# A mixture-of-experts stage: its second product from split fp32r parts to plain fp32

## The chip, the core and the metric

The kernel runs on one core of a Trainium2 chip. The core has a matrix engine (TensorE, PE in the profile, with its weight loads shown apart as PEld), VectorE (DVE), ScalarE (ACT), GpSimd (POOL) and SyncE (SP), which run side by side and wait for each other by semaphores. The metric is the device time of one execution in microseconds, as a median over several runs. TensorE accumulates in PSUM; all other tiles named here lie in SBUF unless said.

## What is computed

Two graph layers over 12,500 nodes with 200,000 edges come first (gather, weighted segment sum, dense products, batch norm). Then every node goes through two of eight experts. Only this last stage is touched by the change:

```python
xn = (x - mu) * rsqrt(var + EPS) * gamma + beta
top_vals, top_idx = top_k(xn @ Wr + br, 2)          # 2 of 8 experts for each node
w = softmax(top_vals)
...
h   = gelu(xn @ W1[e] + b1[e])                      # 256 -> 512
y_e = h @ W2[e] + b2[e]                             # 512 -> 256
y   = y + y_e * w_full[..., e, None]
out = x + y
```

Everything is fp32.

## The kernel before

The program is a row of phases with a barrier of all engines after each: planning, the input projection, the two graph layers, then the routing phase (`route_tokens`) and the experts' phase (`run_experts`). The graph layers take most of the time, and the change doesn't touch them.

**Routing phase.** It finishes the second graph layer's batch norm and residual in 14 groups of 7 x 128 nodes, chooses the experts, and scatters each pair (node, weight) by 196 indirect DMAs of POOL (L1568) into a table in DRAM that is sorted by expert. Meanwhile SP loads the eight experts' weights, `w1` and `w2`, each 128 x 1024 for one expert in SBUF. At its end ACT and DVE split `w2` in two parts whose sum is the full value: for each expert, ACT writes `w2_high`, `w2` rounded to the type fp32r (L1483), and the same once more into PSUM (L1486); DVE subtracts that from `w2` in place (L1739), which leaves `w2_low`. Behind the eight subtractions DVE counts each expert's tiles and writes the lists (`tile_slot`, `tile_expert`, `tile_after`) that steer the next phase, up to L1773.

**Experts' phase.** It works on 105 tiles of 256 pairs (node, expert), in order of expert; the last few are padding. A hardware loop runs 13 times over 8 tiles, and one tile is left. Each engine has its own program for tile s, in this order:

- PE: four transposes of the gathered rows of tile s+2 (`turn_rows`, L1910); the first product of tile s+1 (`first_product`, L1925), eight fp32 matmuls with 128 x 128 of `w1` as the stationary operand and 256 columns of the transposed rows as the moving one; the second product of tile s (`second_product`, L1938).
- ACT: scales the transposed rows into `xT` (L1970), takes Gelu of tile s+1 from PSUM back to the same place in PSUM (L1978, four of 128 x 256), weighs tile s's result (L1986).
- DVE: copies the expert's `w1` into a tile buffer (L2014), splits Gelu's output of tile s+1 into `hT_high` (a rounding copy, L2024) and `hT_low` (the rest, L2026), two of each, and adds the second bias (L2034) to tile s.
- POOL: scatters tile s's results into the output with addition (L1884, two indirect DMAs), gathers the rows of tile s+5 (L1867, two).
- SP: lets POOL pass when the scatters that must come first have landed (L1850 to L1852), and loads the table for tile s+6 (L1842).

The second product has eight places (two halves of 128 pairs, four blocks of 128 hidden channels), and in each three matmuls of the split parts: high by high, high by low, low by high. Its stationary operand is 128 x 128 of `hT`, its moving one 256 columns of `w2` at an offset that a register holds, since it depends on the expert:

```python
parts = ((hT_high, w2_high), (hT_high, w2_low), (hT_low, w2_high))
for h in range(H):
    for hg in range(HG):
        for n, (rows_part, w_part) in enumerate(parts):
            last = pe.matmul(ps_2[:, q, h, :], rows_part[:, q, hg, h * P:(h + 1) * P],
                             w_part[:, bass.ds(e * (HG * C) + hg * C, C)], ...)
```

The order on each engine is written out by hand, and nothing reorders it. All buffers between the engines are double, so that the second product of tile s needs what ACT and DVE made while PE worked on the tile before.

Of the kernel before, what the change touches and what calls it, by code (L numbers as in the profile page):

```python
# [17 lines left out]
F32R = mybir.dt.float32r  # L18
# [5 lines left out]
P = 128  # L24
# [65 lines left out]
W1_AT, W2_HIGH_AT, W2_AT = 0, WEIGHT_WORDS, 2 * WEIGHT_WORDS  # L90
# [1190 lines left out]
def route_tokens(nc, d, t):  # L1281


    with phase(nc, "rt") as (sb, ps, sem, ctx):
# [88 lines left out]
        s_kept = sem("s_kept")  # L1373
        s_high = sem("s_high")
        s_low = sem("s_low")
        high_again = ps_y[:].rearrange("p b k c -> p (b k c)").rearrange("p (u w) -> p u w", u=2)
        assert BANKS * 2 * C == 2 * EXPERT_WORDS
# [7 lines left out]
        def _(sp):  # L1385
# [33 lines left out]
            sp.wait_ge(biases, 32)  # L1419

        @block.scalar
        def _(act):
# [56 lines left out]
            act.wait_ge(s_x1, N * BANKS)  # L1479
            for e in range(E):  # L1480
                act.wait_ge(weights[e], 32)
                a, b = e * EXPERT_WORDS, (e + 1) * EXPERT_WORDS
                act.activation(t["ffn_w2_high"][:, a:b], t["ffn_w2"][:, a:b], ACT.Copy).then_inc(s_kept, 1)  # L1483
                if e >= 2:
                    act.wait_ge(s_low, e - 1)
                act.activation(high_again[:, e % 2, :].bitcast(F32R), t["ffn_w2"][:, a:b], ACT.Copy  # L1486
                               ).then_inc(s_high, 1)
            act.wait_ge(s_kept, E)
# [88 lines left out]
        def _(dve):  # L1577
# [156 lines left out]
            for e in range(E):  # L1734
                dve.wait_ge(s_high, e + 1)
                a, b = e * EXPERT_WORDS, (e + 1) * EXPERT_WORDS
                full = t["ffn_w2"][:, a:b]
                dve.wait_ge(s_kept, e + 1)
                dve.tensor_tensor(full.bitcast(F32R), full, high_again[:, e % 2, :], ALU.subtract).then_inc(s_low, 1)  # L1739
            dve.wait_ge(s_low, E)  # L1740
# [49 lines left out]
def run_experts(nc, d, t):  # L1790
# [3 lines left out]
    with phase(nc, "ffn") as (sb, ps, sem, ctx):  # L1794
        E, H = EXPERTS, TILE // P
        w1, w2_high, b1T, b2 = (t[f"ffn_{n}"] for n in ("w1", "w2_high", "b1T", "b2"))
        w2_low = t["ffn_w2"][:].bitcast(F32R)
# [4 lines left out]
        hT_high = sb("hT_high", [P, 2, HG, TILE], F32R)  # L1802
        hT_low = sb("hT_low", [P, 2, HG, TILE], F32R)
# [13 lines left out]
        s_hT_high = sem("s_hT_high")  # L1817
        s_hT_low = sem("s_hT_low")
# [82 lines left out]
        def _(pe):  # L1901
# [15 lines left out]
            def first_product(s, q):  # L1917
                pe.wait_ge(s_xT, s * CG + CG)
                pe.wait_ge(s_w1_tile, s + 1)

                if not isinstance(s, int) or s > 1:
                    pe.wait_ge(s_hT_low, s * 2)
# [36 lines left out]
        def _(act):  # L1959
            act.sem_inc(s_result, 2 * H)  # L1960
            act.preload_act_table(ACT.Gelu)
# [40 lines left out]
        def _(dve):  # L2002
            dve.sem_inc(s_hT_low, 2)
# [13 lines left out]
            def split_hidden(s, q):  # L2017
                for half in range(2):
                    a, b = half * 2, half * 2 + 2
                    dve.wait_ge(s_hidden, s * HG + b)  # L2020

                    if half == 0 and (not isinstance(s, int) or s > 1):
                        dve.wait_ge(s_two, s)
                    dve.tensor_copy(hT_high[:, q, a:b, :], ps_1[:, q, a:b, :]).then_inc(s_hT_high, 1)  # L2024
                    dve.wait_ge(s_hT_high, s * 2 + half + 1)
# [14 lines left out]
            split_hidden(0, 0)  # L2040

            def tile(i, s, k):
                if not isinstance(s, int):
                    take_weight(s + 2, k % 2)
                    split_hidden(s + 1, (k + 1) % 2)
# [15 lines left out]
def kernel_program(nc, d):  # L2061
    with ExitStack() as ctx:
# [55 lines left out]
        for name, first, dt in (("w1", W1_AT, F32), ("w2_high", W2_HIGH_AT, F32R), ("w2", W2_AT, F32)):  # L2118
# [52 lines left out]
```

## Time and profile before

| | us |
|---|---|
| median of 3 runs | 5175.49 (5174.47 to 5176.74) |
| the profiled execution | 5171.31 |
| its span, first to last instruction | 5169.6 |
| mean granted TensorE clock | 0.768 of 2.4 GHz |
| experts' phase, from the first table load to the end | about 4430 to 5170 |
| one tile in the steady loop | 6.76 |

The profile is one execution. In its picture of 40 slices, one of which is 129 us, the experts' phase is the last six digits of each row. Durations of a matmul are modelled: they reach past the start of the next one, so what a stream of matmuls costs is read from the distance of their starts or ends, or from the chain of waits, which cuts the overlap away.

### The profile page before, as it was taken

Reading aid. Unit: us, or ns where it says so; the run is one execution under the profiler, and the core shown is the slowest. Engines: PE = TensorE matmul, PEld = TensorE weight load, DVE = VectorE, ACT = ScalarE, POOL = GpSimd, SP = SyncE. Lnnn points to the kernel's source line nnn. Section 1 sums busy time; section 2 is a strip of 40 time slices with the busy share of each in tenths; the row PEclk is TensorE's granted clock in tenths of the full one; section 3 lists DMA queues with packets and bytes.
Section 4 is the critical chain, followed back from the end, with each engine's and each line's share of the span. In section 5 each row is a group of like instructions: output and inputs, shape, how many; then the busy total and the mean of one; then the engine's idle time right before and its main releaser. Section 6 shows DMA issues by size and latency. Waiting matters only on the chain. (4 is left out here: it accounts for less than half of the span.)

```text
span 5169.6 us, 125636 instructions
## 1 busy us (share of the span) xinstructions
PE 3813.9 (74%) x20036; PEld 3392.9 (66%) x20037; DVE 3151.2 (61%) x9295; ACT 834.6 (16%) x1874; POOL 3724.7 (72%) x3766
## 2 busy tenths in 40 slices
PE   7677777777777776677777777777777466699998
PEld 6566666666666665566666666666666366699998
DVE  7555555555556566655555555555555687566665
ACT  4100000000000001500000000000000365344444
POOL 3577777777777776577777777777777357688787
PEclk9777777777777777867777777777777655899999
DMA  6433333333333333234333333333333287344444
GB/s 190 121 109 110 110 109 109 109 110 109 109 109 109 109 110 93 103 110 110 110 109 109 109 109 110 109 109 109 109 110 109 70 197 163 51 77 78 77 78 75
DMA packets 371981, 559.26 MB, mean 108 GB/s; under 512 B 137057, under 2 KB 266753, under 8 KB 371778
## 3 DMA queue, kind: packets, MB, share of 16 engines
q0 software_dynamic: 190848, 449.23, 33.0%
q1 hardware_dynamic: 141090, 87.80, 7.2%
q10 hardware_dynamic: 39968, 21.44, 1.7%
q14 instruction: 53, 0.43, 0.0%
q8 instruction: 22, 0.36, 0.0%
HBM read 477.60 MB, written 80.47 MB: 108 GB/s over the span
## 5 line engine op out<-in xcount | busy, mean ns | idle before, releaser
L858 POOL DMA_INDIRECT c_messages<-h,c_indices x2996 | 2839.1, 948 | 937.9 <-issue 876.5
L905 PE MATMUL c_partial<-c_onehot,c_messages 128*128 128x128 f32 x12504 | 2542.3, 363 | 1065.7 <-DMA c_messages<-h,c_indices 552.6
L905 PEld LDWEIGHTS c_partial<-c_onehot,c_messages 128*128 128x128 f32 x12504 | 2202.6, 261 | 1396.9 <-DVE c_onehot L923 762.8
L956 DVE TENSOR_TENSOR sums<-sums,c_partial 128x256 f32 x3126 | 1316.2, 421 | 1546.1 <-PE c_partial L905 1457.3
L923 DVE TENSOR_SCALAR c_onehot<-iota,edge_dst,edge_w 128x128 f32<-128x128 f32 x3136 | 1138.0, 363 | 0.1
L844 ACT ACTIVATE sums<-c_z,columns 128x192 f32 x256 | 93.8, 417 | 3667.1 <-DVE z_stats L930 2990.3
L1884 POOL DMA_INDIRECT out<-ffn_result,ffn_table x210 | 335.7, 1599 | 87.0 <-issue 37.9
L1925 PE MATMUL ffn_ps<-ffn_xT,ffn_w_tile 128*128 128x256 f32 x1680 | 382.4, 381 | 0.0
L1925 PEld LDWEIGHTS ffn_ps<-ffn_xT,ffn_w_tile 128*128 128x128 f32 x1680 | 312.8, 191 | 38.6
L1867 POOL DMA_INDIRECT ffn_rows<-tokens,ffn_table x218 | 240.6, 1104 | 67.9 <-issue 62.5
L1568 POOL DMA_INDIRECT table<-rt_entry,rt_slot x196 | 187.9, 959 | 103.8 <-issue 55.6
L1938 PE MATMUL ffn_ps<-ffn_w_high,ffn_hT_high 128*128 x840 | 257.0, 306 | 0.0
L2024 DVE CAST ffn_hT_high<-ffn_ps 128x512 fp32r<-128x512 f32 x210 | 145.1, 691 | 180.2 <-ACT ffn_ps L1978 177.3
L1938 PE MATMUL ffn_ps<-ffn_w_high,ffn_hT_low 128*128 x840 | 237.1, 282 | 0.0
L1938 PE MATMUL ffn_ps<-ffn_w,ffn_hT_high 128*128 x840 | 237.0, 282 | 0.0
L884 PE MATMUL c_z<-sums,w 128*128 x1024 | 210.0, 353 | 0.0
L884 PEld LDWEIGHTS c_z<-sums,w 128*128 128x128 f32 x1024 | 190.9, 218 | 0.0
L1978 ACT ACTIVATE ffn_ps<-ffn_ps,ffn_b1T 128x256 f32<-128x256 f32 x420 | 169.8, 444 | 66.9 <-PE ffn_ps L1925 66.9
L1938 PEld LDWEIGHTS ffn_ps<-ffn_w_high,ffn_hT_high 128*128 128x128 f32 x840 | 160.2, 191 | 2.7
L1938 PEld LDWEIGHTS ffn_ps<-ffn_w,ffn_hT_high 128*128 128x128 f32 x840 | 160.2, 191 | 2.7
L1938 PEld LDWEIGHTS ffn_ps<-ffn_w_high,ffn_hT_low 128*128 128x128 f32 x840 | 160.2, 191 | 0.0
L2026 DVE TENSOR_TENSOR ffn_hT_low<-ffn_ps,ffn_hT_high 128x512 fp32r<-128x512 f32 x210 | 145.2, 691 | 7.2
(189 smaller groups left out, 2508.6 us busy)
## 6 DMA issues: line engine op xcount, KB each, us to landing
c_messages<-h ACTq DMA_DIRECT2D x8320, 1.0 KB
c_messages<-h SPq DMA_DIRECT2D x8320, 1.0 KB
c_messages<-h,c_indices POOLq DMA_INDIRECT x2996
x<-in_x SPq DMA_DIRECT2D x28, 896.0 KB, 6.4
h<-pi_h ACTq DMA_DIRECT2D x14, 896.0 KB
out<-rt_x SPq DMA_DIRECT2D x14, 896.0 KB
tokens<-rt_tokens SPq DMA_DIRECT2D x14, 896.0 KB
h<-ph_h SPq DMA_DIRECT2D x24, 512.0 KB
```

The costliest lines, as they stand in the source:

```text
L858: pool.indirect_dma_start(messages[:, k, :], None, source, bass.IndirectOffsetOnAxis(ap=indices[:, k:k + 1], axis=0)).then_inc(s_message[k ...
L884: last = pe.matmul(z[:, co, :], t["w2"][:, k, co * P:(co + 1) * P], sums[:, k, bass.ds(chunk * Z_COLS, Z_COLS)], start=(k == 0), stop=(k = ...
L905: last = pe.matmul(partial[:, k % TURN_BANKS, g * P:(g + 1) * P], messages[:, slot, g * P:(g + 1) * P], onehot[:, k % TURN_ONEHOTS, :], st ...
L923: return dve.tensor_scalar(onehot[:, slot, :], t["iota"][:], t["edge_dst"][:, bass.ds(step, 1)], t["edge_w"][:, bass.ds(step, 1)], ALU.is_ ...
L956: dve.tensor_tensor(where, where, partial[:, k % TURN_BANKS, 0:C].rearrange("p (g n) -> p g n", g=CG), ALU.add).then_inc(s_added, 1)
L1568: pool.indirect_dma_start(d["table"], bass.IndirectOffsetOnAxis(ap=slot[:, b, c, j:j + 1], axis=0), entry[:, b, c, j, :], None).then_inc(s ...
L1867: pool.indirect_dma_start(rows[:, row_slot, h, :], None, d["tokens"], bass.IndirectOffsetOnAxis(ap=table[:, k, h, 0:1], axis=0)).then_inc( ...
L1884: pool.indirect_dma_start(d["out"], bass.IndirectOffsetOnAxis(ap=table[:, k, h, 0:1], axis=0), result[:, k % 2, h, :], None, compute_op=AL ...
L1925: last = pe.matmul(ps_1[:, q, hg, :], w1_tile[:, q, g * HIDDEN + hg * P:g * HIDDEN + (hg + 1) * P], xT[:, q, g * TILE:(g + 1) * TILE], sta ...
L1938: last = pe.matmul(ps_2[:, q, h, :], rows_part[:, q, hg, h * P:(h + 1) * P], w_part[:, bass.ds(e * (HG * C) + hg * C, C)], start=(hg == 0 ...
L1978: act.activation(ps_1[:, q, hg, :], ps_1[:, q, hg, :], ACT.Gelu, bias=b1T[:, bass.ds(e * HG + hg, 1)]).then_inc(s_hidden, 1)
L2026: dve.tensor_tensor(hT_low[:, q, a:b, :], ps_1[:, q, a:b, :], hT_high[:, q, a:b, :].bitcast(F32), ALU.subtract).then_inc(s_hT_low, 1)
```

## The change

The second product takes plain fp32 operands: one matmul in each of the eight places, `hT` by `w2`, where there were three of split parts. So nothing has to be split. ACT's Gelu writes its result straight to an fp32 tile `hT` in SBUF; DVE's `split_hidden` is gone from the loop; in the routing phase ACT's two copies and DVE's subtraction of each expert's `w2` are gone. Semaphores follow: PE waits for ACT's Gelu (`s_hidden`) where it waited for DVE's split (`s_hT_low`); ACT waits, ahead of a tile's Gelu, until the second product that read this half of `hT` two tiles ago is done (`s_two`), as DVE did; SP waits at the end of the routing phase for the weights' loads, as ACT did.

```diff
@@ route_tokens, end of ACT's program
-            act.wait_ge(s_x1, N * BANKS)
-            for e in range(E):
-                act.wait_ge(weights[e], 32)
-                a, b = e * EXPERT_WORDS, (e + 1) * EXPERT_WORDS
-                act.activation(t["ffn_w2_high"][:, a:b], t["ffn_w2"][:, a:b], ACT.Copy).then_inc(s_kept, 1)
...
-                act.activation(high_again[:, e % 2, :].bitcast(F32R), t["ffn_w2"][:, a:b], ACT.Copy
-                               ).then_inc(s_high, 1)
@@ route_tokens, DVE ahead of the tile lists
-            for e in range(E):
...
-                dve.tensor_tensor(full.bitcast(F32R), full, high_again[:, e % 2, :], ALU.subtract).then_inc(s_low, 1)
-            dve.wait_ge(s_low, E)
@@ run_experts, PE
             def second_product(s, q, e):
-                pe.wait_ge(s_hT_low, s * 2 + 4)
+                pe.wait_ge(s_hidden, s * HG + 2 * HG)
                 pe.wait_ge(s_yb, s + 1)
-                parts = ((hT_high, w2_high), (hT_high, w2_low), (hT_low, w2_high))
                 for h in range(H):
                     for hg in range(HG):
-                        for n, (rows_part, w_part) in enumerate(parts):
-                            last = pe.matmul(ps_2[:, q, h, :], rows_part[:, q, hg, h * P:(h + 1) * P],
-                                             w_part[:, bass.ds(e * (HG * C) + hg * C, C)],
-                                             start=(hg == 0 and n == 0), stop=(hg == HG - 1 and n == 2))
+                        last = pe.matmul(ps_2[:, q, h, :], hT[:, q, hg, h * P:(h + 1) * P],
+                                         w2[:, bass.ds(e * (HG * C) + hg * C, C)],
+                                         start=(hg == 0), stop=(hg == HG - 1))
@@ run_experts, ACT
             def activate(s, q):
                 e = act.value_load(t["tile_expert"][0:1, bass.ds(s, 1)], min_val=0, max_val=E - 1)
+                if not isinstance(s, int) or s > 1:
+                    gate(act, s_two, s, passed)
...
-                    act.activation(ps_1[:, q, hg, :], ps_1[:, q, hg, :], ACT.Gelu,
+                    act.activation(hT[:, q, hg, :], ps_1[:, q, hg, :], ACT.Gelu,
@@ run_experts, DVE
-            def split_hidden(s, q):
...
-                    dve.tensor_copy(hT_high[:, q, a:b, :], ps_1[:, q, a:b, :]).then_inc(s_hT_high, 1)
...
-                    dve.tensor_tensor(hT_low[:, q, a:b, :], ps_1[:, q, a:b, :], hT_high[:, q, a:b, :].bitcast(F32),
-                                      ALU.subtract).then_inc(s_hT_low, 1)
@@ route_tokens, end of SP's program
             sp.wait_ge(biases, 32)
+            for e in range(E):
+                sp.wait_ge(weights[e], 32)
```

On PE, in the loop over the tiles, the second product of a tile before the change, from the first product on (`ffn_w2_high_7954` and `ffn_w2_7955` are the two parts of the second weights; an ISA row is a register's or semaphore's instruction):

```order
L1925 MATMUL ffn_ps_1<-ffn_xT,ffn_w1_tile 128x256 x8
L1932 ISA
L1938 ISA
L1938 MATMUL ffn_ps_2<-ffn_w2_high_7954,ffn_hT_high 128x256
L1938 REGISTER_ALU
L1938 MATMUL ffn_ps_2<-ffn_w2_7955,ffn_hT_high 128x256
L1938 MATMUL ffn_ps_2<-ffn_w2_high_7954,ffn_hT_low 128x256
L1938 ISA
```

The same place in the changed program:

```order
L1900 MATMUL ffn_ps_1<-ffn_xT,ffn_w1_tile 128x256 x8
L1907 REGISTER_ALU
L1911 ISA
L1911 MATMUL ffn_ps_2<-ffn_w2_7954,ffn_hT 128x256
L1911 ISA
L1911 MATMUL ffn_ps_2<-ffn_w2_7954,ffn_hT 128x256
L1911 ISA
L1911 MATMUL ffn_ps_2<-ffn_w2_7954,ffn_hT 128x256
L1911 ISA
L1911 MATMUL ffn_ps_2<-ffn_w2_7954,ffn_hT 128x256 x5
```

The three matmuls stood there eight times in each tile; now it is eight single ones, of the first product's shape, with fewer register instructions between them.

On DVE, at the end of the routing phase, between the last choice of experts and the tile lists, before the change:

```order
L1716 CAST rt_slot<-rt_slot_f 128x14
L1733 COPY chosen_by<-rt_before_tile 128x8
L1739 TENSOR_TENSOR ffn_w2_7955<-ffn_w2_7955,rt_ps_y 128x1024 x8
L1742 COPY ffn_b1T<-rt_ps_c 128x32
L1745 TENSOR_SCALAR rt_counts<-rt_ps_l 128x8
```

And in the changed program:

```order
L1702 CAST rt_slot<-rt_slot_f 128x14
L1719 COPY chosen_by<-rt_before_tile 128x8
L1721 COPY ffn_b1T<-rt_ps_c 128x32
L1724 TENSOR_SCALAR rt_counts<-rt_ps_l 128x8
```

The eight subtractions are gone from between the copy of the counts and the tile lists, which move up behind it.

## Rows read from the trace of the kernel before

**Rows 1.** The page: busy time by engine, then the granted TensorE clock in 40 slices.
```profile
PE 3813.9 (74%) x20036; PEld 3392.9 (66%) x20037; DVE 3151.2 (61%) x9295; ACT 834.6 (16%) x1874; POOL 3724.7 (72%) x3766
PEclk9777777777777777867777777777777655899999
```

**Rows 2.** Windows: 101 whole tiles of the loop; length, busy time by engine, granted clock.
```profile
core 0: us, PE busy (x) PEld busy (x) DVE busy (x) ACT busy (x) POOL busy (x), PEclk, DMA share, GB/s
4460.22:5142.98 682.76, 682.76 (x4446) 641.05 (x4445) 417.57 (x606) 336.31 (x808) 547.87 (x405) 1.00 0.49 78
```

**Rows 3.** Groups of the same 101 tiles: count, busy us, mean ns, idle before.
```profile
L1925 PE MATMUL ffn_ps<-ffn_xT,ffn_w_tile 128*128 128x256 f32 x1616 | 365.5, 379 | 0.0
L1925 PEld LDWEIGHTS ffn_ps<-ffn_xT,ffn_w_tile 128*128 128x128 f32 x1616 | 299.2, 190 | 36.5
L1938 PE MATMUL ffn_ps<-ffn_w_high,ffn_hT_high 128*128 x808 | 247.3, 306 | 0.0
L1938 PEld LDWEIGHTS ffn_ps<-ffn_w_high,ffn_hT_low 128*128 128x128 f32 x808 | 154.1, 191 | 0.0
L2026 DVE TENSOR_TENSOR ffn_hT_low<-ffn_ps,ffn_hT_high 128x512 fp32r<-128x512 f32 x202 | 139.7, 691 | 6.9
L2024 DVE CAST ffn_hT_high<-ffn_ps 128x512 fp32r<-128x512 f32 x202 | 139.6, 691 | 162.6 <-ACT ffn_ps L1978 159.7
L1910 PE MATMUL ffn_ps_x<-ident,ffn_rows 128*128 128x128 f32 x404 | 60.5, 272 | 0.0
```

**Rows 4.** The chain of waits, first tiles of the loop: start us, us, what.
```profile
4441.02 5.83 PE ffn_ps L1925 x16
...
4450.75 2.87 PE ffn_ps L1938 x24
4453.62 0.44 PE ffn_ps_x L1910 x4
4454.06 3.46 PE ffn_ps L1925 x16
```

**Rows 5.** Timeline of the input projection, eight fp32 matmuls of one tile pair.
```profile
103.34 1.89 PE L589 MATMUL pi_product<-first_w,pi_xnT 128*128 128x256 f32 x8
```

**Rows 6.** What POOL waited for between 4460 and 5150 us: total, times, longest.
```profile
POOL ffn_rows L1867 <- issue: 58.8, 193, 0.3
POOL out L1884 <- issue: 36.6, 118, 0.9
```

**Rows 7.** Timeline of the routing phase's end: last subtractions, last list, last table scatter.
```profile
4391.52 3.53 DVE L1739 TENSOR_TENSOR ffn_w<-ffn_w,rt_ps_y 128x1024 fp32r<-128x1024 f32 x3
4403.29 1.22 DVE L1739 TENSOR_TENSOR ffn_w<-ffn_w,rt_ps_y 128x1024 fp32r<-128x1024 f32 x1 [0.67 <-ACT rt_ps_y L1486]
4420.49 0.21 DVE L1773 TENSOR_SCALAR tile_after<-rt_after_i 1x113 int32<-1x113 int32 x1
4416.53 0.96 POOL L1568 DMA_INDIRECT table<-rt_entry,rt_slot  x1 [0.30 <-issue]
```

**Rows 8.** The barrier behind it, line 114: instruction, count, duration ns, first and last start.
```profile
L114 POOLq DRAIN  x1: 8071/8071/8071, 4420.4 to 4420.4; - x1
L114 POOLq DRAIN  x1: 3005/3005/3005, 5165.1 to 5165.1; - x1
```

**Rows 9.** Groups between 4350 and 4470 us, the copies on ACT.
```profile
L1483 ACT ACTIVATE ffn_w_high<-ffn_w 128x1024 fp32r<-128x1024 f32 x8 | 8.3, 1040 | 0.0
```

**Rows 10.** The chain of waits from the second product of the third tile from last.
```profile
5140.28 2.88 PE ffn_ps L1938 x24
...
5145.44 0.46 POOL out L1884
...
5147.37 3.71 DMA out<-ffn_result,ffn_table
...
5152.94 0.46 POOL out L1884
...
5161.36 1.58 POOL out L1884
```

More of the change, by code:

```diff
@@ L17 @@
 F32 = mybir.dt.float32
-F32R = mybir.dt.float32r
 BF16 = mybir.dt.bfloat16
@@ L89 @@
 assert EXPERT_WORDS == HG * C
-W1_AT, W2_HIGH_AT, W2_AT = 0, WEIGHT_WORDS, 2 * WEIGHT_WORDS
+W1_AT, W2_AT = 0, 2 * WEIGHT_WORDS
 assert W2_AT + WEIGHT_WORDS <= CG * (NODES_PAD + P) and WEIGHT_WORDS <= NODES_PAD < W2_AT
@@ L1372, in route_tokens @@
         s_b1T = sem("s_b1T")
[L1373 to L1377, printed above, removed]
         biases, *weights = t["ffn_loaded"]
@@ L1478, in _ @@
             ratio_of(N - 1)
-            act.wait_ge(s_x1, N * BANKS)
-            for e in range(E):
-                act.wait_ge(weights[e], 32)
-                a, b = e * EXPERT_WORDS, (e + 1) * EXPERT_WORDS
-                act.activation(t["ffn_w2_high"][:, a:b], t["ffn_w2"][:, a:b], ACT.Copy).then_inc(s_kept, 1)
-                if e >= 2:
-                    act.wait_ge(s_low, e - 1)
-                act.activation(high_again[:, e % 2, :].bitcast(F32R), t["ffn_w2"][:, a:b], ACT.Copy
-                               ).then_inc(s_high, 1)
-            act.wait_ge(s_kept, E)
         @block.tensor
@@ L1733, in _ @@
             dve.tensor_copy(t["chosen_by"][:], before_tile[:, G, :]).then_inc(s_const2, 1)
-            for e in range(E):
[L1735 to L1738, printed above, removed]
-                dve.tensor_tensor(full.bitcast(F32R), full, high_again[:, e % 2, :], ALU.subtract).then_inc(s_low, 1)
-            dve.wait_ge(s_low, E)
             dve.wait_ge(s_b1T, 1)
@@ L1795, in run_experts @@
         E, H = EXPERTS, TILE // P
-        w1, w2_high, b1T, b2 = (t[f"ffn_{n}"] for n in ("w1", "w2_high", "b1T", "b2"))
-        w2_low = t["ffn_w2"][:].bitcast(F32R)
+        w1, w2, b1T, b2 = (t[f"ffn_{n}"] for n in ("w1", "w2", "b1T", "b2"))
         table = sb("table", [P, TABLES, H, 2], I32)
@@ L1801, in run_experts @@
         w1_tile = sb("w1_tile", [P, 2, CG * HIDDEN], F32)
-        hT_high = sb("hT_high", [P, 2, HG, TILE], F32R)
-        hT_low = sb("hT_low", [P, 2, HG, TILE], F32R)
+        hT = sb("hT", [P, 2, HG, TILE], F32)
         yb = sb("yb", [P, 2, H, C], F32)
@@ L1816, in run_experts @@
         s_hidden = sem("s_hidden")
-        s_hT_high = sem("s_hT_high")
-        s_hT_low = sem("s_hT_low")
         s_two = sem("s_two")
@@ L1921, in first_product @@
                 if not isinstance(s, int) or s > 1:
-                    pe.wait_ge(s_hT_low, s * 2)
+                    pe.wait_ge(s_hidden, s * HG)
                 for hg in range(HG):
@@ L1960, in _ @@
             act.sem_inc(s_result, 2 * H)
+            act.sem_inc(s_hidden, HG)
             act.preload_act_table(ACT.Gelu)
@@ L2002, in _ @@
         def _(dve):
-            dve.sem_inc(s_hT_low, 2)
             dve.sem_inc(s_yb, 2)
@@ L2015, in take_weight @@
                                 ).then_inc(s_w1_tile, 1)
-            def split_hidden(s, q):
[L2018 to L2023, printed above, removed]
-                    dve.tensor_copy(hT_high[:, q, a:b, :], ps_1[:, q, a:b, :]).then_inc(s_hT_high, 1)
-                    dve.wait_ge(s_hT_high, s * 2 + half + 1)
-                    dve.tensor_tensor(hT_low[:, q, a:b, :], ps_1[:, q, a:b, :], hT_high[:, q, a:b, :].bitcast(F32),
-                                      ALU.subtract).then_inc(s_hT_low, 1)
             def bias_two(s, q):
@@ L2039, in _ @@
             take_weight(1, 1)
-            split_hidden(0, 0)
             def tile(i, s, k):
@@ L2044, in tile @@
                     take_weight(s + 2, k % 2)
-                    split_hidden(s + 1, (k + 1) % 2)
                 bias_two(s, k % 2)
@@ L2117, in kernel_program @@
             normalize_sums(nc, d, t, "c2")
-        for name, first, dt in (("w1", W1_AT, F32), ("w2_high", W2_HIGH_AT, F32R), ("w2", W2_AT, F32)):
+        for name, first, dt in (("w1", W1_AT, F32), ("w2", W2_AT, F32)):
             t[f"ffn_{name}"] = nc.alloc_sbuf_tensor_at(f"ffn_{name}", [P, WEIGHT_WORDS], dt, offset=sums_at + first * 4)
```

## The prediction

> **What bounds the kernel now.** Start with the page: over the whole span PE is busy 74% and POOL 72%, which says little, since these are averages over unlike phases; the clock row tells that the last five slices, the experts' loop, run at 0.9 or more of the full clock and the graph layers don't [rows 1]. So read the loop by itself. The window over 101 whole tiles is 682.76 us long, PE is busy for all of it, and the granted clock is 1.00, which is 2.4 GHz [rows 2]. A tile takes 682.76 / 101 = 6.76 us. The groups of the same stretch show no idle time ahead of PE's matmuls [rows 3]. A PE that is never idle can hide a wait under modelled ends, so look at the chain of waits too: it runs from PE line to PE line with no other engine between, 0.44 us for four transposes, 3.46 us for the first product, 2.87 us for the second [rows 4]. They add up to 6.77 us, which is the tile. In the loop TensorE's own streaming is the bound, and what PE gains or loses in a tile, the kernel gains or loses about a hundred times.
>
> The others have room. POOL is nearest: 547.87 us busy [rows 2] and about 95 us of its own issue [rows 6], 643 us for 101 tiles or 6.4 us each. DVE has 417.57 / 101 = 4.1 us, ACT 336.31 / 101 = 3.3 us [rows 2].
>
> **The second product.** Removed are 24 matmuls of split parts in each tile, at 2.87 us [rows 4], which is 0.120 us each. Added are eight plain fp32 matmuls with 128 x 128 stationary and 256 columns moving. The profile of before has that shape: the first product is eight such matmuls in the program and 16 instructions in the trace (1616 in 101 tiles [rows 3]), and takes 3.46 us [rows 4], 0.216 us an instruction and 0.432 us a matmul. It has weights as the stationary operand and data as the moving one, the new product the other way round. The input projection has it that way round (first_w moving): eight instructions take 1.89 us, of which the last has its full duration of 0.38 us (as in rows 3), so seven steps take 1.51 us, again 0.216 each [rows 5]. So I take 3.46 us for the new second product. A plain fp32 matmul costs 3.6 of the split ones (0.432 / 0.120), and it replaces only three. The difference is 3.46 - 2.87 = **+0.59 us a tile**.
>
> A page of the Trainium skill puts this at nearly the same price from the other side. "FP8 and Floating Point Precision", section TensorE Precision Notes, has true fp32 take four passes through the array, and "TensorE: Matmul & The Clock Gate", section Back-to-back issue gap, gives a pass of N columns N / 2.4 ns and about 2.5 ns more; my estimate by both is 8 x 4 x 109 ns = 3.49 us for the new product, against the 3.46 us in the rows, and the sum would be 3 us higher.
>
> Could it cost more? The moving operand sits at a register's offset, which neither fp32 product of the trace has. Before, eight places of a tile have that too, and 24 matmuls still follow each other at 0.120 us, with register rows between them; in the new order fewer register rows stand between matmuls that last 3.6 times as long. I take nothing for it. The upper bound: the split products are slower than a quarter of an fp32 matmul (0.120 against 0.432 / 4 = 0.108), and if that excess of 0.012 us belongs to the offset or to the fresh stationary operand, 16 instructions would carry 0.19 us a tile. Both fp32 products of the trace have the same pace, so the lower bound is the 3.46 us itself.
>
> **The clock.** PE had been streaming when the clock stood at 1.00, and it will go on streaming without a break; the one first product before that, at half the clock, took 5.83 us [rows 4] and stays as it is. No cost.
>
> **The split in the loop.** DVE loses two roundings and two subtractions of 691 ns in each tile [rows 3], 2.76 us. All of it lay beside PE, which had no idle time, so it gives nothing back. PE's new wait is for ACT's Gelu, one step earlier in the same row, so it can only come sooner. ACT writes to SBUF, not PSUM, four times a tile; it has 3.3 us of work in a tile that now takes 7.35, so even twice the time for each would not reach PE. ACT's new wait, for the second product of two tiles ago, is met before ACT comes to it: ahead of it on ACT stands the weighing of that very tile's result. Behind it are four Gelus, waited for by PE a whole tile later. POOL with 6.4 us was below the old tile and is further below the new one.
>
> **The routing phase.** Removed are 16 copies of ACT and DVE's eight subtractions, which held DVE from 4391.52 to 4404.51 [rows 7]. The lists behind them, which ended at 4420.70, will end some 13 us earlier. But they weren't the last: POOL's last table scatter starts at 4416.53 [rows 7], POOL leaves its wait for the landings at 4420.4, and then spends 8.07 us in a drain ahead of the barrier, until 4428.5, when DVE's last list has been done for 7.8 us [rows 8]. POOL's scatters depend on slots that were ready before the subtractions began, and they keep their pace of 1.26 us through them. I take **0 us** for this. The bounds: POOL's drain at the end of the experts' phase, with DVE quiet, took 3.0 us [rows 8]; if DVE's late work has a part in the 8.07 us, up to 5 us come back, and 13 us is what DVE gives at most. It can't become slower, since only work goes away. SP's new wait for the weights costs nothing: ACT's eight copies of them had no idle time ahead [rows 9], and DVE's last subtraction, which reads the last of them, began at 4403.29 [rows 7]; behind SP only the barrier is queued, for which POOL is last.
>
> **The end.** How many second products count? The chain of waits leaves PE at 5143.16, after the third tile from last, and then goes by POOL's scatter at 5145.44, its landing, the next scatter at 5152.94 and the last at 5161.36 [rows 10]: the last tiles are padding that write the same rows, and each waits for the one before to land. The scatters of two successive tiles are 7.50 us apart there. With the longer tile, the result of the second tile from last comes 7.35 us after the one ahead of it, still 0.15 us inside that. So 103 of the 105 second products move the end, and the stretch behind them stays.
>
> **Sum.** 103 x 0.586 us (3.456 - 2.870, with one more digit from 16 x 0.216 and 24 x 0.1196) = 60.4 us, and nothing on the other side. The profiled execution took 5171.31 us, its span 5169.6 and 1.7 around it: it would take 5231.7. It lies 4.2 us under the median of the three runs, whose 5175.49 us gives **5236 us**, 1.2% slower.
>
> **The rivals.**
>
> First: *the routing phase gives its 13 us.* If DVE's subtractions do hold back the barrier, through POOL's drain or its descriptors, the sum is 60.4 - 13 = 47.4 and the time 5223. Against it speak the drain that runs on 7.8 us after DVE is through, and the even pace of the scatters [rows 7, 8]. Chance 0.04.
>
> Second: *the fp32 weight loads come out from under the matmuls.* In the loop each matmul has a load of its stationary operand of 190 ns, for fp32 and for the split type alike, and both are hidden [rows 3]. The new product loads fresh fp32 `hT` 16 times a tile. If those didn't overlap, 16 x 0.190 = 3.04 us a tile would come on top, 313 us in 103 tiles, and the time would be 5549. Rows 4 and 5 speak against it: both fp32 products of the trace hide 16 and 8 such loads. Chance 0.02. "TensorE: Matmul & The Clock Gate" of the Trainium skill, section Weight-path perf modes, has a fast weight load only for operands that aren't fp32, which speaks against this change; the trace doesn't show a longer load for fp32 (190 against 191 ns), nor one that is late.
>
> Third, on the other side: *a plain fp32 matmul goes through in one instruction.* The transposes are fp32 too and have one instruction for each in the program, 404 for 101 tiles [rows 3], four in 0.44 us [rows 4], or 0.11 us for 128 columns. At that rate eight matmuls of 256 columns take 8 x 0.22 = 1.76 us, 1.11 us less than now, and 103 tiles give 114 us: 5061. It decides from 2.87 / 8 = 0.359 us a matmul downwards, and the two fp32 products that are no transposes both cost 0.432. Chance 0.02.
>
> Fourth: *the loop is really paced by something else*, POOL above all, and PE only looks full. Then the longer product would fill time that was lost, and the time would stay within 0.2%. The chain with its three PE lines and 6.77 us for 6.76 leaves no such gap, and 6.76 + 0.59 is beyond POOL's 6.4 in any case. Chance 0.01.
>
> The forecast keeps 0.91.
>
> **How the numbers follow.** About 0.2% (10 us) is what a measurement of this kernel can tell from no change. The range begins where the drain gives back 5 us and the changed kernel's median lies as low as the profiled execution (5231.7 - 5 = 5227) and ends where part of the 0.19 us a tile is real (5236 + 14 = 5250, three quarters of 103 x 0.19). Faster has the third rival's 0.02, the same 0.01, slower the rest.
>
> **What would show it.** The new second product as 16 instructions a tile, 3.46 us in the chain; a tile of 7.35 us with PE still busy throughout at clock 1.00; Gelu off PE's path; POOL waiting about 1 us a tile longer for ACT. In the routing phase DVE ends its lists near 4408 and POOL's drain still ends near 4428. It would be wrong if the 16 instructions came at another pace than 0.216 us, if PE showed gaps ahead of the second product, or if the experts' phase began earlier.

## The result, and the profile after

| | before | after |
|---|---|---|
| median, us (6 runs each) | 5174.14 (5172.26 to 5176.74) | 5234.51 (5232.19 to 5241.75) |
| ratio, 95% interval | | 1.0118 (1.0105 to 1.0131) |
| the profiled execution, us | 5171.31 | 5235.52 |
| its span, us | 5169.6 | 5233.8 |
| mean granted clock | 0.768 | 0.769 |
| from POOL's drain (L114, now L113) to the end, us | 749.2 | 808.8 |

The medians lie 60.4 us apart. The last row is worked out from the two traces: the span's end less the start of the drain that ends the routing phase (4420.4 us in [rows 8], 4425.0 below). It takes the earlier phases out, which vary: in ten traces, whose code is the same up to the routing phase, that drain starts anywhere from 4420.4 to 4435.7 us.

The page of the changed kernel, busy time and granted clock, answers to [rows 1]:

```profile
PE 3884.5 (74%) x19196; PEld 3417.2 (65%) x19197; DVE 2853.3 (55%) x8867; ACT 824.7 (16%) x1858; POOL 3699.4 (71%) x3766
PEclk9777777777777776877777777777777555999999
```

DVE has 298 us less, and its share falls from 61% to 55%; PE has 840 instructions less and 71 us more. The kernel got slower while DVE and ACT got less to do and POOL's same 3766 instructions took 25 us less. The window over 101 whole tiles, the columns as in [rows 2]:

```profile
4465.99:5207.49 741.50, 741.50 (x3634) 654.25 (x3634) 139.84 (x202) 341.18 (x808) 523.86 (x404) 1.00 0.45 72
```

741.50 / 101 = 7.34 us a tile, where it was 6.76. PE is busy for all of it as before, at a granted clock of 1.00; DVE falls from 417.57 us to 139.84. The chain of waits, first tiles of the loop, as in [rows 4] (start us, us, what):

```profile
4445.75 5.11 PE ffn_ps L1900 x16
4450.86 0.44 PE ffn_ps_x L1885 x4
4451.30 3.46 PE ffn_ps L1900 x16
4454.75 3.45 PE ffn_ps L1911 x16
4458.20 0.44 PE ffn_ps_x L1885 x4
```

The second product (L1911) has 16 instructions and takes 3.45 us, where 24 took 2.87. It now costs what the first product (L1900) costs, and nothing stands between the three PE lines. The groups of instructions over the whole span, for the engines around it (count, busy us, mean ns, idle before and what ended it):

```profile
L1911 PEld LDWEIGHTS ffn_ps<-ffn_w,ffn_hT 128*128 128x128 f32 x1680 | 319.9, 190 | 42.7
L1954 ACT ACTIVATE ffn_hT<-ffn_ps,ffn_b1T 128x256 f32<-128x256 f32 x420 | 175.1, 469 | 54.2 <-PE ffn_ps L1900 54.2
L1859 POOL DMA_INDIRECT out<-ffn_result,ffn_table x210 | 335.6, 1598 | 170.7 <-ACT ffn_result L1962 138.3
```

The loads of fp32 `hT` take 190 ns and lie beside the matmuls. Gelu into SBUF takes 469 ns (444 into PSUM in the trace of before) and waits for nothing but the first product. POOL now waits longer for ACT's result. What POOL and DVE waited for between 4480 and 5200 us (total, times, longest):

```profile
POOL out L1859 <- ACT ffn_result L1962: 121.7, 98, 1.5
DVE ffn_yb L1997 <- PE ffn_ps L1911: 552.8, 98, 5.7
```

POOL stands 1.24 us for it in each of 98 tiles, DVE 5.6 us for the second product: the time is in PE. The end of the routing phase, DVE's last list and POOL's last table scatter in the timeline, as in [rows 7]:

```profile
4414.08 0.21 DVE L1752 TENSOR_SCALAR tile_after<-rt_after_i 1x113 int32<-1x113 int32 x1
4421.38 0.96 POOL L1554 DMA_INDIRECT table<-rt_entry,rt_slot  x1 [0.31 <-issue]
```

And the barrier behind it, by source line, as in [rows 8]:

```profile
L113 DVEq DRAIN  x1: 17/17/17, 4414.5 to 4414.5; - x1
L113 POOLq DRAIN  x1: 8071/8071/8071, 4425.0 to 4425.0; - x1
```

DVE reaches the barrier 10.5 us before POOL begins its drain, and the drain takes 8071 ns all the same. At the other end of the kernel, the chain from the last second product on the path, as in [rows 10]:

```profile
5204.02 3.47 PE ffn_ps L1911 x16
...
5209.86 0.46 POOL out L1859
...
5211.79 3.72 DMA out<-ffn_result,ffn_table
...
5217.32 0.46 POOL out L1859
...
5225.71 1.58 POOL out L1859
```

The chain leaves PE at 5207.49, where it was 5143.16: 64.33 us later. The first full-speed first product began at 4451.30 against 4447.30 (in [rows 4], 4441.02 + 5.83 + 0.44), which is 4.00 us from what lies ahead of it. The 60.33 us that remain are the loop, 103 second products of 0.586 us. Behind them 26.3 us are left, against 26.4. Of the 4.00 us, the phases up to POOL's drain brought 4.6 us more; the one first product ahead of the full clock took 5.11 us here and 5.83 before. The granted clock rises within it (in the kernel before 0.50 from 4441 to 4444 us, 0.71 in the mean from 4444 to 4447, then 1.00), and its length lies between 4.45 and 5.93 us in the ten traces. So a stretch from the drain to the end carries up to 1.5 us that have nothing to do with the versions compared.

### The profile page after: what moved, and what is told of

Its sections match the earlier page's. It is cut to its first block and busy times, and to the rows that moved or that the text cites. A ratio compares the mean times of both kernels' runs of the same rounds, so it can differ in the third digit from the quotient of the medians.

```text
span 5233.8 us, 122773 instructions
## 1 busy us (share of the span) xinstructions
PE 3884.5 (74%) x19196; PEld 3417.2 (65%) x19197; DVE 2853.3 (55%) x8867; ACT 824.7 (16%) x1858; POOL 3699.4 (71%) x3766
## 5 line engine op out<-in xcount | busy, mean ns | idle before, releaser
L1859 POOL DMA_INDIRECT out<-ffn_result,ffn_table x210 | 335.6, 1598 | 170.7 <-ACT ffn_result L1962 138.3
L1997 DVE TENSOR_TENSOR ffn_yb<-ffn_ps,ffn_b 128x512 f32<-128x512 f32 x105 | 72.6, 692 | 590.6 <-PE ffn_ps L1911 590.6
L1900 PE MATMUL ffn_ps<-ffn_xT,ffn_w_tile 128*128 128x256 f32 x1680 | 381.7, 381 | 0.0
L1911 PE MATMUL ffn_ps<-ffn_w,ffn_hT 128*128 x1680 | 379.6, 379 | 0.0
L1911 PEld LDWEIGHTS ffn_ps<-ffn_w,ffn_hT 128*128 128x128 f32 x1680 | 319.9, 190 | 42.7
L1900 PEld LDWEIGHTS ffn_ps<-ffn_xT,ffn_w_tile 128*128 128x128 f32 x1680 | 312.8, 191 | 38.0
L1842 POOL DMA_INDIRECT ffn_rows<-tokens,ffn_table x218 | 216.9, 995 | 68.0 <-issue 66.1
L1954 ACT ACTIVATE ffn_hT<-ffn_ps,ffn_b1T 128x256 f32<-128x256 f32 x420 | 175.1, 469 | 54.2 <-PE ffn_ps L1900 54.2
L1962 ACT ACTIVATE ffn_result<-ffn_yb,ffn_table 128x256 f32<-128x256 f32 x210 | 95.3, 501 | 365.0 <-DVE ffn_yb L1997 365.0
L1231 PE MATMUL ph_product<-x,ph_a 128*128 128x256 f32 x392 | 87.7, 388 | 49.7 <-ACT ph_a L1197 49.7
L1231 PEld LDWEIGHTS ph_product<-x,ph_a 128*128 128x128 f32 x392 | 76.6, 196 | 61.0 <-issue 50.3
L588 PE MATMUL pi_product<-first_w,pi_xnT 128*128 128x256 f32 x392 | 100.5, 385 | 15.4 <-DVE pi_biased L526 15.1
L1989 DVE COPY ffn_w_tile<-ffn_w 128x1024 f32 x106 | 73.6, 695 | 68.0 <-issue 32.6
```

What stands on the lines that cost most here:

```text
L1231: last = pe.matmul(product[:, j, 0:C], a[:, u, k, j * P:(j + 1) * P], w1[:, k, :], start=(k == 0), stop=(k == CG - 1))
L1842: pool.indirect_dma_start(rows[:, row_slot, h, :], None, d["tokens"], bass.IndirectOffsetOnAxis(ap=table[:, k, h, 0:1], axis=0)).then_inc( ...
L1859: pool.indirect_dma_start(d["out"], bass.IndirectOffsetOnAxis(ap=table[:, k, h, 0:1], axis=0), result[:, k % 2, h, :], None, compute_op=AL ...
L1900: last = pe.matmul(ps_1[:, q, hg, :], w1_tile[:, q, g * HIDDEN + hg * P:g * HIDDEN + (hg + 1) * P], xT[:, q, g * TILE:(g + 1) * TILE], sta ...
L1911: last = pe.matmul(ps_2[:, q, h, :], hT[:, q, hg, h * P:(h + 1) * P], w2[:, bass.ds(e * (HG * C) + hg * C, C)], start=(hg == 0), stop=(hg ...
L1954: act.activation(hT[:, q, hg, :], ps_1[:, q, hg, :], ACT.Gelu, bias=b1T[:, bass.ds(e * HG + hg, 1)]).then_inc(s_hidden, 1)
```

## The experiments

The theory: PE's stream is the bound of the loop, and each tile pays the price of 16 instructions of 0.216 us; what went from DVE, ACT and the routing phase lay beside something longer. Its rivals: part of the gain on DVE or in the routing phase does come through, and hides a price above 0.586 us; or another engine stands right behind PE. Each ratio is against the kernel before on the same chip, whose median there was between 5173.5 and 5182.0 us (5182.04 for narrow_fp32 and wide_512). The table gives beside the times the stretch from POOL's drain to the end in each trace.

| run | median, us | ratio to before (95%) | drain to end, us |
|---|---|---|---|
| before | 5174.14 | | 749.2 |
| after | 5234.51 | 1.0118 (1.0105 to 1.0131) | 808.8 |
| route_split_kept | 5236.01 | 1.0115 (1.0098 to 1.0132) | 810.0 |
| loop_split_kept | 5234.65 | 1.0114 (1.0097 to 1.0130) | 809.3 |
| narrow_fp32 | 5257.55 | 1.0143 (1.0126 to 1.0160) | 821.6 |
| wide_512 (one run) | 5171.47 | | 737.0 |
| two_parts | 5158.26 | 0.9964 (0.9950 to 0.9978) | 733.8 |
| two_blocks | 5150.51 | 0.9952 (0.9935 to 0.9968) | 726.0 |
| two_parts_act_copy | 5231.89 | 1.0108 (1.0091 to 1.0125) | 804.0 |
| two_blocks_act_copy | 5145.84 | 0.9940 (0.9927 to 0.9954) | 718.9 |

### The routing phase alone: route_split_kept

The kernel after, with the split of the second weights put back where it was; nothing reads the low part.

```diff
+                act.activation(t["ffn_w2_high"][:, a:b], t["ffn_w2"][:, a:b], ACT.Copy).then_inc(s_kept, 1)
...
+                act.activation(high_again[:, e % 2, :].bitcast(F32R), t["ffn_w2"][:, a:b], ACT.Copy
+                               ).then_inc(s_high, 1)
...
+                dve.tensor_tensor(t["ffn_w2_high"][:, a:b], t["ffn_w2"][:, a:b], high_again[:, e % 2, :],
+                                  ALU.subtract).then_inc(s_low, 1)
```

> The changed kernel with the routing phase's split of the second weights put back: ACT's 16 copies and DVE's eight subtractions run as before and write a part that nobody reads. My theory: the barrier behind the routing phase waits for POOL's drain of 8.07 us in any case, so the time is the changed kernel's, 5234.5 us within 3, and the drain is 8.07 us again. The rival (the split held back the barrier, and its removal gave something): up to 13 us slower, 5247.

Measured: 5236.01 us, 1.0115. The barrier, by source line:

```profile
L114 POOLq DRAIN  x1: 8071/8071/8071, 4425.4 to 4425.4; - x1
L114 DVEq DRAIN  x1: 17/17/17, 4426.1 to 4426.1; - x1
```

DVE now comes to the barrier 0.7 us after POOL began its drain, 11 us later than without the split, and POOL's drain takes 8071 ns in both. From the drain to the end the two traces differ by 1.2 us, of which 0.8 us are the first product ahead of the full clock (5.93 us here, 5.11 in the kernel after). So the 13 us of the rival don't come, and nothing is left that these traces could tell from zero. The drain takes 8.07 us whether DVE comes before it or after its start.

### The loop's split alone: loop_split_kept

The kernel after, with Gelu in place in PSUM and DVE's two passes put back: the first copies Gelu's output to the fp32 `hT`, the second writes a difference that no one reads, and PE waits for it.

```diff
-                    act.activation(hT[:, q, hg, :], ps_1[:, q, hg, :], ACT.Gelu,
+                    act.activation(ps_1[:, q, hg, :], ps_1[:, q, hg, :], ACT.Gelu,
...
+                    dve.tensor_copy(hT[:, q, a:b, :], ps_1[:, q, a:b, :]).then_inc(s_hT, 1)
+                    dve.wait_ge(s_hT, s * 2 + half + 1)
+                    dve.tensor_tensor(hT_low[:, q, a:b, :], ps_1[:, q, a:b, :], hT[:, q, a:b, :],
+                                      ALU.subtract).then_inc(s_hT_low, 1)
```

> The changed kernel with DVE's work of the loop put back: Gelu writes to PSUM in place, DVE copies it to the fp32 operand and subtracts into a part that nobody reads, two of each in a tile, and PE waits for DVE. The second product is the plain fp32 one. My theory: DVE's 2.76 us a tile lie beside PE, so the time is the changed kernel's, 5234.5 us within 4, with a tile of 7.35 us. The rival (freeing DVE gave a part back, and the plain product cost more than it looks): slower by that part, 0.1 us a tile is 10 us.

Measured: 5234.65 us, 1.0114. The window from 4470 to 5190 us:

```profile
4470.00:5190.00 720.00, 720.00 (x3530) 634.18 (x3529) 404.19 (x589) 326.21 (x784) 508.73 (x393) 1.00 0.46 72
```

DVE is busy for 404 us of the 720, against 136 in the same window of route_split_kept, which has no split in the loop. PE is busy throughout in both, and the times are the same. The 2.76 us a tile that DVE lost were worth nothing as long as PE was the bound.

### The price of an instruction: narrow_fp32 and wide_512

The prediction left a bound open: the split matmuls take 0.120 us where a quarter of an fp32 matmul takes 0.108. narrow_fp32 is the kernel after with each fp32 matmul cut into two of 128 columns, so twice the instructions, loads and register offsets for the same columns. wide_512 is the kernel before with 12 split matmuls of 512 columns in the place of 24 of 256, so half of each for the same columns; it multiplies the wrong blocks.

```diff
-                    for hg in range(HG):
-                        last = pe.matmul(ps_2[:, q, h, :], hT[:, q, hg, h * P:(h + 1) * P],
-                                         w2[:, bass.ds(e * (HG * C) + hg * C, C)],
+                    for v in range(2):
+                        for hg in range(HG):
+                            last = pe.matmul(ps_2[:, q, h, v * P:(v + 1) * P], hT[:, q, hg, h * P:(h + 1) * P],
+                                             w2[:, bass.ds(e * (HG * C) + hg * C + v * P, P)],
```

```diff
-                for h in range(H):
+                wide_out = ps_2[:, q, :, :].rearrange("p h c -> p (h c)")
+                for h in range(1):
...
-                            last = pe.matmul(ps_2[:, q, h, :], rows_part[:, q, hg, h * P:(h + 1) * P],
-                                             w_part[:, bass.ds(e * (HG * C) + hg * C, C)],
+                            last = pe.matmul(wide_out, rows_part[:, q, hg, h * P:(h + 1) * P],
+                                             w_part[:, bass.ds(e * (HG * C) + min(hg, 2) * C, 2 * C)],
```

> The changed kernel with each fp32 matmul of the second product cut in two of 128 columns: 32 instructions a tile instead of 16, the same columns in all, twice the loads of the stationary operand, twice the places with a register's offset. The question is what the split matmuls' 0.1196 us (256 columns, against 0.108 for a quarter of an fp32 matmul) paid for. If the columns set the pace and an instruction adds 2.5 ns (0.216 us is 512 steps at 2.4 GHz and 2.7 ns), 32 x 0.109 = 3.50 us a tile, 0.04 more than the changed kernel: 5239 us. If the load of the stationary operand can't come faster than one in 0.1196 us, 32 x 0.1196 = 3.83 us a tile, 0.37 more: 5273 us. If each place with a register's offset costs 0.012 us, 16 x 0.012 = 0.19 us a tile: 5254.

> The kernel before with 12 split matmuls of 512 columns a tile in place of 24 of 256: one half of the pairs times two blocks of the second weights, so the output is another one. The same columns, half the loads. If the loads set 0.1196 us a matmul, it falls to the columns here: 512 / 2.4 GHz + 2.7 ns = 0.216 us, 12 of them 2.59 us. If every split matmul carries 0.012 us whatever its width, 0.228 us, 12 of them 2.73 us. The distance of their starts tells it; the time goes to POOL's pace either way, near 5160 us.

Measured: narrow_fp32 5257.55 us, 1.0143; from the drain to the end 12.8 us more than after. Its chain of waits in the loop:

```profile
4704.40 3.57 PE ffn_ps L1912 x32
4707.97 0.44 PE ffn_ps_x L1885 x4
4708.41 3.46 PE ffn_ps L1900 x16
```

The 32 instructions take 0.1116 us each, and 0.12 us a tile is all that 16 more instructions, 16 more loads and 8 more offsets cost. That lies between the expectation's 0.04 us, for columns and 2.5 ns an instruction, and its 0.19 us, for the offsets; an instruction stands 5 ns above its columns, not 2.5. The loads don't set the pace of 0.120 us, since instructions with a load each come at 0.1116 here. The eight offsets of the changed kernel cost nothing beside matmuls of 256 columns (3.45 us against 3.46 for the first product, which has none); what part of the 0.12 us belongs to the eight new ones, and what to the instruction, this run doesn't tell. wide_512 took 5171.47 us in its one run, 12.2 us less than before from the drain to the end, of which 1.4 us are the first product ahead of the full clock (4.45 against 5.83 us). The expected 5160 us, POOL's pace, was not reached: the chain from 4600 to 5000 us still has PE lines only. One tile of it:

```profile
4701.09 2.75 PE ffn_ps L1939 x12
4703.84 0.44 PE ffn_ps_x L1910 x4
4704.27 3.46 PE ffn_ps L1925 x16
4707.73 2.77 PE ffn_ps L1939 x12
```

12 of 512 columns take 0.229 us each. Columns at 2.4 GHz are 213 ns of that, so 16 ns are over; at 256 columns it was 0.120 against 107, 13 ns over. The excess goes with the instruction more than with the columns (24 carry 0.31 us of it, 12 carry 0.19), and it is seen with the split type alone: taken as two passes of their columns, the fp32 instructions of 0.216 and 0.1116 us are only 2 to 5 ns over. The Trainium skill, page "TensorE: Matmul & The Clock Gate", section Back-to-back issue gap, gives N / 2.4 ns and about 2.5 for a lone matmul. Read as two passes for each instruction, an estimate from that is 216 and 109 ns for the two fp32 shapes, near the 216 and 112 here; for the split shapes it is 109 and 216, under the 120 and 229 that the chains show. What the 13 to 16 ns are stays open.

### What stands right behind PE: two_parts and two_blocks

Both take work from PE, to see how soon another engine stops the gain. two_parts is the kernel before without high by low, so 16 split matmuls in a tile; two_blocks is the kernel after with only the first two of the four hidden blocks in the sum.

```diff
-                parts = ((hT_high, w2_high), (hT_high, w2_low), (hT_low, w2_high))
+                parts = ((hT_high, w2_high), (hT_low, w2_high))
```

```diff
-                    for hg in range(HG):
+                    for hg in range(HG // 2):
```

> The kernel before with one of the three split matmuls left out (high by low), so 16 fp32r matmuls a tile: part of the sum is missing. PE alone would need 0.44 + 3.46 + 1.91 = 5.81 us a tile. If PE's streaming were the only bound, 103 x 0.95 = 98 us less than before: 5076. My theory has POOL next, at 6.4 us a tile by its busy time and its issue: 103 x 0.39 = 40 less, 5134, PE with gaps; with all four gaps of 0.3 us between POOL's instructions counted (5.42 + 1.2 = 6.6 us) 14 less, 5160. The rival that something else paced the loop before: 5174.

> The changed kernel with two of the four blocks of hidden channels left out of the second product, so eight fp32 instructions a tile fewer: part of the sum is missing. PE alone: 0.44 + 3.46 + 1.73 = 5.63 us a tile, 103 x 1.73 = 178 us less than the changed kernel: 5056. My theory has POOL next; without the split on DVE its gathers are shorter (0.995 against 1.10 us), so 5.19 + 1.2 = 6.4 us a tile: 103 x 0.96 = 99 less, 5136. If the split on DVE doesn't matter to POOL, this comes out at the same tile time as the kernel before with two parts.

Measured: two_parts 5158.26 us, 0.9964, two_blocks 5150.51 us, 0.9952. Taken off PE were 8 x 0.120 = 0.96 us a tile by the one (99 us in 103 tiles, against before), 1.73 us by the other (178 us, against after). From the drain to the end they gave back 15.4 and 82.8 us. POOL's groups in two_parts between 4600 and 5000 us:

```profile
L1884 POOL DMA_INDIRECT out<-ffn_result,ffn_table x121 | 199.5, 1648 | 42.6 <-issue 31.7 <-SPq L1852 9.3 <-ACT ffn_result L1986 1.5
L1867 POOL DMA_INDIRECT ffn_rows<-tokens,ffn_table x121 | 121.8, 1007 | 36.9 <-issue 33.2 <-ACT ffn_result L1986 2.1 <-SPq L1852 1.5
```

And in two_blocks:

```profile
L1859 POOL DMA_INDIRECT out<-ffn_result,ffn_table x122 | 199.2, 1633 | 42.2 <-issue 33.8 <-SPq L1827 7.5 <-ACT ffn_result L1962 0.9
L1842 POOL DMA_INDIRECT ffn_rows<-tokens,ffn_table x122 | 121.9, 999 | 37.2 <-issue 36.0 <-SPq L1827 0.9 <-ACT ffn_result L1962 0.3
```

In both, busy and idle time of the two groups fill the 400 us, and hardly any of the idle time is a wait for ACT: POOL is the bound for nearly all of that stretch. A tile takes 400 / 60.5 = 6.61 us in the one and 400 / 61 = 6.56 in the other, though DVE splits in the one and not in the other. For two_parts the figure with all four gaps held (6.6 us, 5160), and the one by the prediction's 6.4 us (5134) missed; so did 6.4 us for two_blocks (5136). The gathers took 1007 ns beside DVE's split and 999 without it, so the split isn't what made them longer in the kernel before. In front of each of the four DMAs of a tile stands a gap of about 0.33 us (79.5 us in 242, waits for landed scatters among them; 0.30 alone); the prediction's 95 us of issue for 101 tiles were 311 of 404 such gaps, since a gap that ends a wait is put down to the wait. Before the change POOL was some 0.15 us a tile behind PE, not 0.35.

### What POOL's DMAs meet: the two copies on ACT

Between 4600 and 5000 us the gathers took 1109 ns in the mean in the trace of before, 1081 in wide_512 and about 1000 in the others; the scatters took some 1600 ns, but 1648 in two_parts and 1633 in two_blocks. A single gather in the timeline of before, near the end of the loop:

```profile
5143.71 1.34 POOL L1867 DMA_INDIRECT ffn_rows<-tokens,ffn_table  x1 [0.30 <-issue]
5144.24 0.69 DVE L2014 COPY ffn_w_tile<-ffn_w 128x1024 f32 x1 [0.26 <-issue]
...
5150.58 0.98 POOL L1867 DMA_INDIRECT ffn_rows<-tokens,ffn_table  x1 [0.30 <-issue]
```

The one beside DVE's copy of `w1` takes 1.34 us, the other 0.98. Not every meeting costs as much: in those 400 us of the kernel before, 51 gathers had DVE's copy beside them for more than half a microsecond and took 0.98 to 1.50 us, 1.22 in the mean; the 55 that had only DVE's other work beside them took 1.01. In two_parts and two_blocks the copy mostly falls on a scatter. So the last two runs move that copy from DVE to ACT, in two_parts and in two_blocks (the same edit in both):

```diff
+            def take_weight(s, q):
+                e = act.value_load(t["tile_expert"][0:1, bass.ds(s, 1)], min_val=0, max_val=E - 1)
...
+                act.activation(w1_tile[:, q, :], w1[:, bass.ds(e * (CG * HIDDEN), CG * HIDDEN)], ACT.Copy
+                               ).then_inc(s_w1_tile, 1)
...
                     scale_rows(s + 2, k % 2)
+                    take_weight(s + 2, k % 2)
                     activate(s + 1, (k + 1) % 2)
...
-                dve.tensor_copy(w1_tile[:, q, :], w1[:, bass.ds(e * (CG * HIDDEN), CG * HIDDEN)]
-                                ).then_inc(s_w1_tile, 1)
```

> The kernel with two of the three split matmuls (high by low is missing from the sum), and the copy of the expert's first weights (128 x 1024 a tile) on ACT instead of DVE. There POOL sets the pace, 6.6 us a tile, and one of its four DMAs a tile lasts about 0.33 us longer than the others. My theory: that is the one which meets DVE's copy; with the copy on ACT all four keep their short times (2 x 1.60 + 2 x 0.98 + 4 x 0.30 = 6.36 us), so the tile is about 6.4 us and the time 103 x 0.2 = 20 to 25 us under the kernel with two parts: ratio to the kernel before 0.992. The rival: the longer DMA is POOL's own, or set by the scatters' landing: ratio 0.9964 as with two parts. If ACT with 4.4 us of work a tile becomes late, slower than that.

Measured: 5231.89 us, 1.0108, far from the expectation. The chain of waits, one tile of it:

```profile
4702.48 0.81 ACT ffn_ps L1985 x2
...
4703.31 0.70 DVE ffn_hT_high L2026
...
4704.65 0.69 DVE ffn_hT_high L2026
...
4706.34 0.70 DVE ffn_yb L2036
...
4707.15 0.08 ACT ffn_result L1993
...
4708.43 0.18 ACT ffn_xT L1970
...
4709.81 0.81 ACT ffn_ps L1985 x2
```

There is no PE and no POOL in this turn. ACT and DVE wait for each other in a ring: Gelu, DVE's two halves of the split, DVE's bias, which is in DVE's queue behind the split, ACT's weighing, which waits for the bias, and behind that on ACT the scaling, the copy of 1.05 us and the next Gelu. One turn is 7.33 us here. Less the copy it would be about 6.3 us, an estimate. In two_parts, with the copy on DVE, stretches of the chain show the same ring: there DVE's bias comes at 4756.83, 4763.05 and 4769.27 us, 6.22 us a turn. The kernel before has the same order of work, so besides POOL this ring stood under PE's 6.76 us. The scatters got shorter, from 1648 to 1598 ns, and the gathers from 1007 to 997, but this run can't tell what that is worth.

> The changed kernel with two of the four blocks of hidden channels in the second product (part of the sum is missing), and the copy of the expert's first weights on ACT instead of DVE. With two parts of split operands that move made the tile 7.27 us: ACT's weighing, scaling, copy and Gelu, then DVE's split and bias, then ACT again form a ring, in which the copy takes 1.05 us. Here DVE's split is not in the ring. My theory: the ring is then no bound, POOL is, and its DMAs keep their short times, 5.16 us busy a tile instead of 5.26, with the same 1.3 us between them: tile 6.46 us against 6.56 with the copy on DVE, ratio to the kernel before 0.993 (0.9952 with the copy on DVE). The rival: ACT's copy is late on any path and the tile goes over 7 us, ratio about 1.005.

Measured: 5145.84 us, 0.9940. By the times alone the intervals of the two ratios overlap (0.9935 to 0.9968 without the move). The traces, one of each, are clearer: 718.9 us from the drain to the end, against 726.0, of which 1.0 us is the first product ahead of the full clock (4.86 against 5.85 us). POOL's groups between 4600 and 5000 us:

```profile
L1859 POOL DMA_INDIRECT out<-ffn_result,ffn_table x124 | 198.2, 1599 | 43.1 <-issue 33.2 <-SPq L1827 8.4 <-ACT ffn_result L1969 1.5
L1842 POOL DMA_INDIRECT ffn_rows<-tokens,ffn_table x123 | 122.7, 997 | 37.5 <-issue 36.0 <-SPq L1827 1.5
```

The scatters' mean falls from 1633 to 1599 ns, and from tile to tile the scatters start 6.50 us apart where it was 6.56: 0.06 us, near the 2 x 0.034 that the two scatters lost. ACT's copy, at the same work, leaves the DMAs beside it at their short times. So where POOL is the bound, the DMA that meets DVE's copy costs the kernel, by some 6 us here; the 0.33 us from which two_parts_act_copy was forecast was the size of single meetings, not their mean.

None of the versions that compute the whole sum is faster than the kernel before.

## Why the prediction was right, and what it missed

It forecast 5236 us (5227 to 5250) with 0.97 for slower; 5234.51 was measured. The mechanism was the one it gave, a bound by PE's stream and the price of 16 fp32 instructions a tile; the misses lie beside it. Step by step:

- **The bound.** PE before and after: the chain holds only PE lines, 6.77 and 7.35 us a tile. The fourth rival, a loop paced by something else, falls with it.
- **The second product.** 3.45 us in the chain, forecast 3.46; 16 instructions at 0.216 us, as in the products from which the price was taken. The second rival (loads that come out) and the third (one instruction for a matmul) had the rows against them and fell: x16, 190 ns, hidden.
- **The upper bound of 0.19 us** wasn't real: 3.45 us at the register's offset, with fresh operands, is no more than the first product takes.
- **The clock**, put at no cost: the loop ran at 1.00 in both. But the one first product ahead of the full clock was not "at half the clock" throughout and did not stay as it was: 5.11 us, where it took 5.83.
- **The split in the loop**, put at nothing: loop_split_kept shows it.
- **The routing phase**, put at 0 us: route_split_kept shows it to within the 1.2 us of its trace, and with it the first rival falls. The stamps near 4408 and 4428 were missed: the lists ended at 4414.3 and the drain at 4433.1. In this execution the drain starts 4.6 us later than in that of before. Measured from the last table scatter, the lists end 11.3 us earlier than before (7.1 us ahead of its start, where they ended 4.2 us after it), not 13.
- **The end**: 103 second products, and a stretch behind them that changed by 0.1 us.
- **POOL's 6.4 us a tile** was too low; two_parts and two_blocks show some 6.6. The step failed by counting as issue only the gaps that the profile calls so. It cost nothing here, as the change moved PE away from POOL. In a forecast of a faster second product it would have been the wrong term: two_parts gave 15 us of the 99 taken from PE.

The sum, 60.4 us, agrees with the medians' difference of 60.4 and with the loop's 60.33 in the traces. The traces carry that agreement; the runs spread over 4.5 and 9.6 us, so that their medians meet the sum to the last digit is luck. The 1.5 us between forecast and result are for the most part the starting point: 5175.49 was the median of three runs, 5174.14 is that of six. The two profiled executions differ by 64.2 us, of which some 4 us come from ahead of the loop.

## What to carry to other kernels

Where the chain of waits holds one engine, price a change by that engine's instructions in the same shape elsewhere in the trace: here three split matmuls (3 x 0.120 us) were cheaper than one plain fp32 matmul (0.432 us), and no work saved on other engines could pay for it. Before counting what a freed engine gives at a barrier, look at who comes last there and what that engine still does. When asking who is next, count the gap ahead of every instruction of that engine, also of those that end a wait, and look for rings of two engines: ACT and DVE in two_parts_act_copy set the pace at 57% and 46% busy (228.59 and 184.81 of 400 us).

## What the runs showed of the hardware

- The split type's matmuls carry 13 ns (256 columns) and 16 ns (512 columns) above their columns at 2.4 GHz; fp32 instructions of 256 and 128 columns carry about 2 and 5 ns above 213 and 107, their columns taken twice.
- POOL's drain behind the table scatters took 8071 ns to the nanosecond in all ten traces, whether DVE came to the barrier some 10 us ahead of it or 0.6 to 0.9 us after its start.
- A copy of 128 x 1024 fp32 on DVE from SBUF to SBUF stretched the gathers of POOL beside it from about 1.0 to 1.22 us in the mean, at most 1.50, in the kernel before; DVE's passes that read PSUM didn't (997 ns for the gathers in loop_split_kept, with DVE busy three times as long as in the kernel after). The same copy on ACT, 1.05 us long, didn't either: the scatters beside it in two_parts_act_copy, the first of each tile, took 1.61 to 1.64 us, as the first ones do in the kernel before.
